# Three dense heads and five gathered ones, and the expert weights by a plain DMA

**Profiler page.** How to read it: one execution, slowest core, us unless ns; L and a number is a source line. 1 busy time by engine, 2 the same in 40 slices (tenths; PEclk the granted TensorE clock), 3 DMA queues, 4 the chain that set the end, 5 groups by cost and what they waited for, 6 DMA issues and landing times.

```text
span 16550.9 us, 366769 instructions
## 1 busy us (share of the span) xinstructions
PE 13256.8 (80%) x86403; PEld 11400.2 (69%) x86403; DVE 12016.8 (73%) x57270; ACT 8651.5 (52%) x31873; POOL 12483.6 (75%) x12808
## 2 busy tenths in 40 slices
PE   4888888788877878888877878888878887787787
PEld 4776767677766766677766766766667676666676
DVE  5777777777777777777777777777777777777776
ACT  3555555555555555555555555555555555555554
POOL 4777777777777777777777777777777777777777
PEclk8887887888788888788888887888888888888888
DMA  2222222222222222222222222222222222222222
GB/s 63 52 52 52 52 52 52 52 52 52 52 52 52 52 52 52 52 52 52 52 52 52 52 52 52 52 52 52 52 52 52 52 52 52 52 52 52 52 52 51
DMA packets 439122, 866.30 MB, mean 52 GB/s; under 512 B 224984, under 2 KB 227900, under 8 KB 437196
## 3 DMA queue, kind: packets, MB, share of 16 engines
q0 software_dynamic: 411792, 835.85, 19.8%
q1 hardware_dynamic: 25660, 16.59, 0.4%
HBM read 845.17 MB, written 6.44 MB: 51 GB/s over the span
## 4 chain that ended last, share of the span: by engine, by line
POOL 70%; issue 24%; PE 3%; DVE 2%; POOLq 1%; DVEq 1%; DMA 0%; SPq 0%; ACT 0%; ACTq 0%
POOL rows L364 67%; POOL emb L364 2%; PE kv_ps L1199 1%; POOL expert_w L364 1%; PE pair_ps L1165 1%; PE dense_ps L1178 0%; DMA expert_w<-expert_table,index_cur 0%; DVE pair_weight L741 0%; POOLq L313 0%; PE turn_ps L1227 0%; PE turn_ps L1226 0%; POOLq L380 0%; DVE rest L760 0%; PE turn_ps L1243 0%; PE turn_ps L1239 0%
## 5 line engine op out<-in xcount | busy, mean ns | idle before, releaser
L364 POOL DMA_INDIRECT rows<-in_kv_table,row_index x12288 | 11994.8, 976 | 3819.2 <-issue 3738.2
L576 ACT ACTIVATE diag<-C,weight 128x128 f32<-128x128 f32 x12288 | 3889.8, 390 | 0.0
L565 ACT ACTIVATE pair_exp<-pair_ps 128x256 f32<-128x256 f32 x4096 | 1568.2, 383 | 3778.7 <-PE pair_ps L1168 3730.1
L1199 PE MATMUL kv_ps<-diag,rows 128*128 128x128 f32 x24576 | 3318.9, 294 | 26.5 <-DMA rows<-in_kv_table,row_index 26.5
L1178 PE MATMUL dense_ps<-pair_weight,table 128*128 128x128 f32 x16384 | 3173.1, 325 | 200.5 <-DVE pair_weight L741 188.6
L1199 PEld LDWEIGHTS kv_ps<-diag,rows 128*128 128x128 f32 x24576 | 3222.6, 212 | 27.1 <-issue 27.1
L1165 PE MATMUL pair_ps<-scoreT,sel_sb 128*128 128x128 f32 x16384 | 3220.8, 327 | 0.0
L1165 PEld LDWEIGHTS pair_ps<-scoreT,sel_sb 128*128 128x128 f32 x16384 | 2572.1, 223 | 346.9 <-issue 217.0
L1178 PEld LDWEIGHTS dense_ps<-pair_weight,table 128*128 128x128 f32 x16384 | 2614.4, 227 | 273.3 <-issue 251.8
L1239 PE MATMUL turn_ps<-b_probsT,v_rows 128*64 128x128 f32 x2048 | 496.9, 330 | 2064.8 <-DVE b_probsT L878 2064.7
L741 DVE SCALAR_TENSOR_TENSOR pair_weight<-pair_ps,pair_exp 128x256 f32<-128x256 f32 x4096 | 1728.2, 422 | 339.3 <-ACT pair_exp L565 279.2
(11 more groups left out here) (209 smaller groups left out, 20544.4 us busy)
## 6 DMA issues: line engine op xcount, KB each, us to landing
rows<-in_kv_table,row_index POOLq DMA_INDIRECT x12288
emb<-in_emb,index_cur POOLq DMA_INDIRECT x387, 2.4
out<-out_sb SPq DMA_DIRECT2D x128, 32.0 KB
expert_table<-rows SPq DMA_DIRECT2D x1, 2193.0 KB, 9.6
expert_w<-expert_table,index_cur POOLq DMA_INDIRECT x129
rows<-in_wr SPq DMA_DIRECT2D x1, 2048.0 KB, 8.2
sel_sb<-in_sel SPq DMA_DIRECT2D x1, 2048.0 KB, 12.7
key_no_f<-in_key_no SPq DMA_DIRECT2D x1, 512.0 KB, 8.2
```

The costliest lines, as they stand in the source:

```text
L364: return nc.gpsimd.indirect_dma_start(out=dst, out_offset=None, in_=table, in_offset=bass.IndirectOffsetOnAxis(ap=index, axis=0))
L565: nc.scalar.activation(pair_exp[:, t % 2, :], pair_ps[t % 2][:, 0:GROUP_COLS], ACT.Exp).then_inc(pair_exp_ready, 1)
L576: last = nc.scalar.activation(diag[:, h % 2, k, :], ident, ACT.Copy, scale=weight[:, h, k:k + 1])
L1199: last = mm(kv_ps[:, 128 * (h % 2):128 * (h % 2) + TOK], rows[:, h, k, :], diag[:, h % 2, k, :], start=(k == 0), stop=(k == TOP - 1))
```

**Starting point.**

| what | value |
| --- | --- |
| median time of 3 runs | 16549.77 us (16548.1 to 16552.38) |
| span of the profiled execution | 16550.9 us |
| TensorE (PE) busy | 13256.8 us, 80% |
| VectorE (DVE) busy | 12016.8 us, 73% |
| GpSimd (POOL) busy | 12483.6 us, 75% |
| ScalarE (ACT) busy | 8651.5 us, 52% |
| share of POOL in the chain that ended last | 70%, and 24% issue |
| granted TensorE clock from 8000 to 9293 us | 0.82 |

**Task.**

```python
def _L1_ffn_ref(x, Wq_pk, pk_keys, Wq, keys_table, values_table, Wo):
    q = (x @ Wq).reshape(b, n, HEADS, DIM) * DIM ** (-0.5)
    kv_scores, indices = _pk(x, Wq_pk, pk_keys)      # top 16 of 64 x 64 key pairs, softmax over the 16
    ind = indices + offsets[None, None, :, None]     # 4096 rows to a head
    k = jnp.einsum('bnhk,bnhkd->bnhd', kv_scores, keys_table[ind])
    v = jnp.einsum('bnhk,bnhkd->bnhd', kv_scores, values_table[ind])
    sim = jnp.einsum('bihd,bjhd->bhij', q, k)
    ...
    return out @ Wo
# the feed-forward layer: one expert for the whole sequence, in two layers
for l in range(n_layers):
    ...
    h = jax.nn.relu(shared + routed + h)
```

**Modification.** GATHERED goes from 6 to 5, so that DENSE becomes 3. There are now 48 dense groups to a sequence, spread over the 32 steps: one or two to a step. VectorE does the first of a step ahead of the attention's work, the second behind it. The code transposes of dense heads get half a PSUM bank of their own (the unused half of kv_ps) in place of the front's banks. GpSimd no longer gathers the expert weights: SyncE reads the row number from index_all and issues one plain DMA for each sequence, and TensorE and ScalarE wait for it where the weights are used, not VectorE at the beginning of the front.

```diff
-GATHERED = 6
+GATHERED = 5
 DENSE = HEADS - GATHERED
-UNITS = [HEAD_B, 0, 1, 2, 3, HEAD_A, 4, 5]
-SUMS_AT = {0: 0, 1: 1, 2: 2, 3: 3, 4: 4, 6: 5}
-DIAGONALS_AT = {0: 1, 1: 2, 2: 3, 3: 4, 4: 5, 7: 0}
...
+UNITS = [D_THIRD, 0, 1, D_FIRST, 2, 3, D_SECOND, 4]
+SUMS_AT = {0: 0, 1: 1, 3: 2, 4: 3, 6: 4}
+DIAGONALS_AT = {0: 1, 1: 2, 3: 3, 4: 4, 7: 0}
+UNIT_GROUPS = DENSE * GROUPS
+def groups_at(step):
+    return range(step * UNIT_GROUPS // FRONT_STEPS, (step + 1) * UNIT_GROUPS // FRONT_STEPS)
...
-        code_ps = {HEAD_B: front_b, HEAD_A: front_a}
+        code_ps = kv_ps[:, 256:512]
... SyncE
+            def expert(s, first=False):
+                if not first:
+                    sp.wait_ge(ffn_ps_ready, s)
+                    hold(sp, s)
+                row = sp.value_load(index_all[0:1, bass.ds(s, 1), 3:4], min_val=0, max_val=EXPERTS * 128)
+                sp.dma_start(expert_w[:, :], expert_table[bass.ds(row, 128), :]).then_inc(expert_arrived, 16)
...
+            with sp.Fori(0, RUN - 3) as i:
+                expert(i + 3)
+                store(i)
... GpSimd, token_rows
-                    pool.wait_ge(ffn_ps_ready, s)
-                    hold(pool, s)
                 for n, table in enumerate((emb2, emb3, emb4)):
                     gather(emb[:, n, :], table, index_cur[:, n:n + 1]).then_inc(emb_loaded, 16)
-                gather(expert_w[:, :], expert_table, index_cur[:, 3:4]).then_inc(expert_arrived, 16)
... VectorE, front, step 0
                     dve.wait_ge(emb_loaded, 48 * s + 48)
-                    hold(dve, s)
-                    dve.wait_ge(expert_arrived, 16 * s + 16)
                     hold(dve, s)
... VectorE, body
+                        dense_first(i, u * STEPS + step)
                         backs(i, u, step)
-                        dense(i, u * STEPS + step)
+                        dense_second(i, u * STEPS + step)
... TensorE, front: the waits for codeT_ready ahead of steps 6 and 25 go; step 10 gets
+                    if n == 0:
+                        pe.wait_ge(expert_arrived, 16 * s + 16)
+                        hold(pe, s)
... TensorE, body
                         step_start(i, u, step)
-                        dense_pairs(i, u * STEPS + step)
+                        dense_first(i, u * STEPS + step)
                         step_end(i, u, step)
                         front(i + 2, u * STEPS + step)
+                        dense_second(i, u * STEPS + step)
```

More of the change, by code:

```diff
@@ L37 @@
 SEQS, TOK, DIM = 128, 128, 64
+RUN = SEQS
 GRAMS = (2, 3, 4)
@@ L63 @@
 NOT_RANKED = 64
-HEAD_A, HEAD_B = GATHERED, GATHERED + 1
-UNITS = [HEAD_B, 0, 1, 2, 3, HEAD_A, 4, 5]
-SUMS_AT = {0: 0, 1: 1, 2: 2, 3: 3, 4: 4, 6: 5}
-DIAGONALS_AT = {0: 1, 1: 2, 2: 3, 3: 4, 5: 5, 7: 0}
+D_FIRST, D_SECOND, D_THIRD = GATHERED, GATHERED + 1, GATHERED + 2
+UNITS = [D_THIRD, 0, 1, D_FIRST, 2, 3, D_SECOND, 4]
+SUMS_AT = {0: 0, 1: 1, 3: 2, 4: 3, 6: 4}
+DIAGONALS_AT = {0: 1, 1: 2, 3: 3, 4: 4, 7: 0}
+DENSE_AT = [u for u, h in enumerate(UNITS) if h >= GATHERED]
+UNIT_GROUPS = DENSE * GROUPS
+def groups_at(step):
+    return range(step * UNIT_GROUPS // FRONT_STEPS, (step + 1) * UNIT_GROUPS // FRONT_STEPS)
 C_ID, C_CAUSAL, C_BLOCK, C_IOTA, C_GRAM, C_PART, C_EPS = 0, 128, 256, 320, 320 + PAIRS, 323 + PAIRS, 324 + PAIRS
@@ L305, in tower @@
         pair_ps_ready, pair_exp_ready, pair_weight_ready = sem("pair_ps_ready"), sem("pair_exp_ready"), sem("pair_weight_ready")
-        dense_done, dense_set = [sem("dense_done_a"), sem("dense_done_b")], sem("dense_set")
+        dense_done, dense_set = [sem(f"dense_done{d}") for d in range(DENSE)], sem("dense_set")
         tables_loaded, y_ps_ready = sem("tables_loaded"), sem("y_ps_ready")
@@ L353, in store @@
                 sp.dma_start(out[bass.ds(s, 1), :, :].rearrange("a t d -> t (a d)"), out_sb[:, :]).then_inc(out_stored, 16)
-            with sp.Fori(0, SEQS) as s:
+            def expert(s, first=False):
[4 more added lines that the diff above has]
+                sp.dma_start(expert_w[:, :], expert_table[bass.ds(row, 128), :]).then_inc(expert_arrived, 16)
+            sp.wait_ge(cur_ready, 1)
+            sp.wait_ge(experts_stored, 16)
+            expert(0, first=True)
+            expert(1)
+            expert(2)
+            with sp.Fori(0, RUN - 3) as i:
+                expert(i + 3)
+                store(i)
+            for s in range(RUN - 3, RUN):
                 store(s)
-            sp.wait_ge(out_stored, 16 * SEQS)
-            sp.wait_ge(experts_stored, 16)
+            sp.wait_ge(out_stored, 16 * RUN)
+            sp.wait_ge(expert_arrived, 16 * RUN)
         @block.gpsimd
@@ L383, in head_rows @@
                     gather(rows[:, h, k, :], kv_table, row_index[:, h, k:k + 1]).then_inc(rows_loaded[h], 16)
-            pool.wait_ge(experts_stored, 16)
             token_rows(0, first=True)
@@ L390, in _ @@
             token_rows(2)
-            with pool.Fori(0, SEQS - 2) as i:
+            with pool.Fori(0, RUN - 2) as i:
                 for h in range(GATHERED):
@@ L398, in _, with dense_head, group_count, not_last @@
             for h in range(GATHERED):
[L399 to L415, removed]
+                pool.wait_ge(kv_done, (RUN - 2) * GATHERED + h + 1)
+                head_rows(RUN - 1, h)
+            pool.wait_ge(emb_loaded, 48 * (RUN + 1))
+        def dense_head(s, q):
+            return (q // GROUPS, s, q % GROUPS) if q < (DENSE - 1) * GROUPS else (DENSE - 1, s + 1, q % GROUPS)
+        def group_count(s, q):
+            return s * UNIT_GROUPS + q + GROUPS + 1
+        def not_last(s):
+            return not isinstance(s, int) or s < RUN - 1
+        def code_count(s, h):
+            return s * DENSE + [UNITS[u] for u in DENSE_AT].index(h) + 1
         class Kv:
@@ L486, in front @@
                     hold(act, s)
+                    if n == 1:
+                        act.wait_ge(expert_arrived, 16 * s + 16)
+                        hold(act, s)
                     bias = {} if n == 0 else {"bias": expert_w[:, 2 * HID + n - 1:2 * HID + n]}
@@ L555, in codes @@
                 if h >= GATHERED:
-                    act.wait_ge(code_ps_ready, s * DENSE + (h == HEAD_A) + 1)
+                    act.wait_ge(code_ps_ready, code_count(s, h))
                     hold(act, s)
-                    copy(scoreT[:, h - GATHERED, :], code_ps[h][:, 0:TOK])
-                    copy(codeT[:, h - GATHERED, :], code_ps[h][:, TOK:2 * TOK]).then_inc(codeT_ready, 1)
+                    copy(scoreT[:, h - GATHERED, :], code_ps[:, 0:TOK])
+                    copy(codeT[:, h - GATHERED, :], code_ps[:, TOK:2 * TOK]).then_inc(codeT_ready, 1)
             def dense(s, t):
@@ L565, in dense, with dense_first, dense_second @@
                 nc.scalar.activation(pair_exp[:, t % 2, :], pair_ps[t % 2][:, 0:GROUP_COLS], ACT.Exp).then_inc(pair_exp_ready, 1)
+            def dense_first(s, step):
+                q = groups_at(step)[0]
+                if not_last(s) or q < UNIT_GROUPS - GROUPS:
+                    dense(s, q)
+            def dense_second(s, step):
+                for q in groups_at(step)[1:]:
+                    if not_last(s) or q < UNIT_GROUPS - GROUPS:
+                        dense(s, q)
             def diagonals(s, h, step, steps=STEPS):
@@ L606, in unit_diagonals @@
                     elif not last_seq:
-                        act.wait_ge(kv_done, s * GATHERED + GATHERED - 1)
+                        act.wait_ge(kv_done, s * GATHERED + GATHERED)
                         hold(act, s)
@@ L622, in _ @@
             diagonals(0, 0, 0, steps=1)
-            for t in range(GROUPS, 2 * GROUPS):
+            for t in range(UNIT_GROUPS - GROUPS, UNIT_GROUPS):
                 dense(-1, t)
-            with act.Fori(0, SEQS - 2) as i:
+            with act.Fori(0, RUN - 2) as i:
                 for u in range(HEADS):
@@ L637, in _ @@
                     if u > 0 and step == 0:
[L638 to L642, removed]
+                        codes(RUN - 1, u)
+                    back(RUN - 2, u, step)
+                    dense_first(RUN - 2, u * STEPS + step)
+                    select(RUN - 1, u, step)
+                    unit_diagonals(RUN - 2, u, step)
+                    dense_second(RUN - 2, u * STEPS + step)
             for u in range(HEADS):
                 for step in range(STEPS):
[L645 to L648, removed]
+                    back(RUN - 1, u, step)
+                    dense_first(RUN - 1, u * STEPS + step)
+                    unit_diagonals(RUN - 1, u, step, last_seq=True)
+                    dense_second(RUN - 1, u * STEPS + step)
         @block.vector
@@ L1011, in _ @@
             body(0)
-            with dve.Fori(1, SEQS - 2) as i:
+            with dve.Fori(1, RUN - 2) as i:
                 body(i)
@@ L1015, in _ @@
                 for step in range(STEPS):
[L1016 to L1019, removed]
+                    select(RUN - 1, u, step)
+                    dense_first(RUN - 2, u * STEPS + step)
```

(88 more changed lines are left out.)

**After the run.** Change in run time: +11.6%.

The kernel became slower: 18457.52 us (18441.62 to 18512.53, median of 4 runs) against 16548.93 before, a ratio of 1.1159 with a 95% interval of 1.1143 to 1.1175. That is 1908.6 us, or 14.9 us to each of the 128 sequences.

What follows compares the result with a forecast made beforehand. GpSimd bounds the kernel before, VectorE and TensorE after: VectorE 115 to 128 us, TensorE 113 to 118, so a period of about 120. With 126 bodies and some 480 us at the ends: 15,600 us, 8 in 10 between 15,000 and 16,450.

Steps and rivals of the forecast that it cites:

- GpSimd as the bound before, and relieved by the change: GpSimd's row gathers: 100 cost 128.7 us to a sequence, about the whole period; without 17, the bound moves to VectorE and TensorE.
- The gain from it: GpSimd's floor falls to about 107 us to a sequence; the period should then be about 120 us.
- VectorE's 9.8 us of waiting for GpSimd counted as free room: VectorE's wait for gathered expert weights: 9.8 of its 35 idle us to a sequence were GpSimd's.
- VectorE's other waits, 13 us that "may shrink or grow": VectorE's waits for TensorE and ScalarE, 13 us to a sequence, beside some 12 of drains and short waits that stay.
- VectorE's added busy time: Third dense head on VectorE: some 6.5 us of masks, reduction and comparisons against about 4 saved: plus 9.3, so 103 busy.
- TensorE at the higher clock: TensorE's 129 us at a mixed clock become some 113 to 118 if the pause at a sequence's end goes.
- The rival named in the forecast: Clock stays mixed; TensorE's 129 us and some 8 of short waits become the period, about 17,700 us; slower had 0.12.

**Why the prediction was wrong.**

The forecast was 15,600 us, 6% faster. The kernel took 18457.52 us, 12% slower.

**The main cause: 16 more groups to a sequence in which three engines must meet.** There are two groups in every odd step now. Each second one must pass from TensorE through ScalarE (exponential) to VectorE (mask) and back to TensorE (sum), and each engine goes through its program in a fixed order, so that one that comes early stands still. With ScalarE's exponential and VectorE's mask of those groups left out, and TensorE's matmuls all kept, the kernel took 15905.63 us, 19.9 us less to a sequence than the changed kernel. That is as little as with two dense heads and the same 83 gathers, 15949.51 us: with the meetings the whole 19.6 us that the swap of one head cost was gone. Seen from VectorE, 5.7 of the 19.9 us are the masks' own busy time and 14.3 are idle time. With the meetings kept and most of those groups' matmuls left out, the kernel took 18586.74 us, no less than the change; but the granted clock fell from 0.856 to 0.770 there, so that run does not show that TensorE's work is free.

Three things stay open. How much of the 19.9 us the waits alone cost is not shown, because the exponentials and masks left with them. The clock rose to 0.921 without the meetings, and TensorE was busy 9.4 us less to a sequence with the same matmuls; no run shows the waits at an unchanged clock. And another order might hide the idle time: with the second mask one step later the kernel took 18580.13 us, but no run let TensorE do the second group's matmuls ahead of the front.

**GpSimd as the bound before, and relieved by the change: right.** The chain of waits was 70% GpSimd, and after the change it has none. With two dense heads and the rest of the change (the expert DMA, so 99 gathers in place of 100, the moved waits, the new order of the masks) the kernel took 16355.04 us, 1.5 us less to a sequence.

**The gain from it: wrong in size.** By the forecast, whose gathers cost 1.287 us each, GpSimd's floor fell by 22 us to a sequence, to 107. But the other engines stood close behind: with 83 gathers and still two dense heads the kernel took 15949.51 us, 3.2 us less to a sequence than with 99. So the DMA and the relief gave 4.7 us together.

**VectorE's 9.8 us of waiting for GpSimd counted as free room: this step failed.** The forecast took them off VectorE's idle time and let the other waits stay or shrink, for a period of 115 to 128 us. With two dense heads and 83 gathers VectorE's idle time was (15947.6 - 12007.2) / 128 = 30.8 us, against 35.4 before: less than half of the 9.8 came back. At the copy that had waited for the expert weights VectorE was still idle 2.9 us to a sequence, and the wait for the exponential grew from 279.2 to 1286.7 us in the whole run, 7.9 to a sequence. The new order of the masks can have a part in that growth: with 99 gathers, where GpSimd still was the bound, that wait was 1386.7 us already, and no run has the old order without GpSimd's bound.

**VectorE's other waits, 13 us that "may shrink or grow": the term that was mis-sized.** The range of 115 to 128 us let these waits for TensorE and ScalarE only shrink, and added nothing for the 16 new groups. VectorE's added busy time was well judged, 8.4 us measured against 9.3. Its idle time went from 35.4 to 42.0 us to a sequence in place of the forecast 12 to 25, and in it the wait for the exponential from 2.2 to 24.4 (10.1 with two dense heads and 83 gathers). The forecast priced a dense group by what each engine does for it, and put the hand-offs between them at nothing.

**TensorE at the higher clock: near in busy time, wrong as the limit.** The forecast held 113 to 118 us to a sequence enough, if the pause at the end of a sequence went. TensorE was busy 119.1 us, though the granted clock rose only from 0.820 to 0.856. But it was idle 25.2 us besides, nearly as long as before (25.7), where a period of 120 us left 2 to 7. The long waits became more and shorter ones. Those for the attention's transposed weights, before and after (us in total, times, longest):

```profile
PE turn_ps L1239 <- DVE b_probsT L878: 2064.7, 511, 15.2
...
PE turn_ps L1320 <- DVE b_probsT L936: 1495.6, 1020, 4.2
```

The rival named in the forecast, 17,700 us from 129 us of TensorE's work at a mixed clock and 8 of short waits, had the right sign by another sum: the work was 119.1 us and the idle time 25.2. TensorE's work alone did not set the time: all its matmuls fit into 15905.63 us once the second groups don't meet, with the clock at 0.921. It does count in part: with bf16 matmuls for the scores of all groups TensorE was busy 14.1 us less to a sequence, and the kernel took 17472.18 us, 7.7 us less.

**What to carry to other kernels.**

Price a piece of work that goes from engine to engine by its hand-offs too: count how often engines that each go through a program in a fixed order must meet, and look at what each has left to do while it waits. A wait that the profile shows may give back only the distance to the next bound, here 4.7 us where 9.8 were counted on; a run with that engine's load taken away measures it before anything is built on it. And where the engines wait for one another in turn, a wait that is moved can turn up at the partner, as when VectorE did the second mask one step later: VectorE waited 508 us less for the exponential in the whole run, and TensorE's sum 1407 us more for the mask. Look for it there before calling an order better.

**What the runs showed of the hardware.**

In three kernels TensorE's clock was lower where it stood idle longer. Without the second groups' meetings it was idle 14.6 us to a sequence, in the changed kernel 25.2, and with most matmuls of those groups left out 29.7. The granted clock was 0.921, 0.856 and 0.770, and the sum's matmuls took 305, 325 and 351 ns in the mean, for one and the same instruction. Idle time alone does not settle the clock: with the second mask one step later TensorE was idle 26.4 us, more than in the changed kernel, at a clock of 0.866. The timeline of the kernel with those matmuls left out shows how the clock turns:

```profile
8000.57 0.61 PE L1231 MATMUL pair_ps<-scoreT,sel_sb 128*128 128x128 f32 x4
...
8008.24 0.66 PE L1327 MATMUL turn_ps<-b_probsT,v_rows 128*64 128x128 f32 x2 [6.59 <-DVE b_probsT L936]
...
8008.83 1.23 PE L1231 MATMUL pair_ps<-scoreT,sel_sb 128*128 128x128 f32 x4
...
8020.67 0.66 PE L1231 MATMUL pair_ps<-scoreT,sel_sb 128*128 128x128 f32 x4
```

Ahead of a wait of 6.59 us four matmuls took 0.61 us, behind it the same four took 1.23 us, the lower of the clock's two levels (1.2 and 2.4 GHz), and twelve us later 0.66 again. The Trainium skill, page "TensorE: Matmul & The Clock Gate", section "HAM oscillation — how this bites in real kernels", tells of the same turn: a wait (there for a DMA) lets the clock fall, and the work behind the wait begins at half speed. The trace agrees, with 0.61 against 1.23 us. What this case adds is that work taken away from such a loop can give nothing back: 16128 fewer matmuls made TensorE's busy time only 465.6 us shorter, 3.6 to a sequence, and its idle time grew by 4.6.
